# Final normalisation, addition and store: per batch inside the second gated stage, or in four groups after it

## The diff under test

The final statistics (`f_stats`), inverse root (`f_root`), normalisation (`f_normalised`) and addition (`f_added`) go by batch (two tiles) instead of by four tiles, and in the last layer they stand inside the steps of the gated stage. VectorE does the statistics of batch b-1 and the normalisation of batch b-2 at the end of step b, GpSimd the root of batch b-1 and the sum of batch b-3 at the end of iteration b. The result is stored in eight pieces instead of four. For that, the last layer's loops on GpSimd and VectorE are written out instead of running as hardware loops.

```diff
-        PARTS = 4
+        PARTS = BATCH
...
@@ block.gpsimd
+                def f_root(b):
+                    here = slice(b * UPS, (b + 1) * UPS)
+                    pool.wait_ge(f_var, b + 1)
+                    inverse_root(f_rstd[:, here], f_st2[:, here, 1]).then_inc(f_rstd_ready, 1)
+
+                def f_added(b):
+                    here = slice(b * UPS, (b + 1) * UPS)
+                    pool.wait_ge(f_normed, b + 1)
+                    G.tensor_tensor(f_y[:, here, :], f_y[:, here, :], x1[:, here, :], ALU.add).then_inc(f_ready, 1)
...
-                with pool.Fori(0, BATCH - 3) as b:
-                    pool.wait_ge(attn_added, l * STEPS_B + b * UPS + 4 * UPS)
-                    c_read(m1 + b + 3)
-                    stream_out(b + 3)
-                    rstds(m1 + b + 3)
-
-
-            for f in range(PARTS + 1):
-                if f < PARTS:
-                    here = slice(f * TILES // PARTS, (f + 1) * TILES // PARTS)
-                    pool.wait_ge(f_var, f + 1)
-                    inverse_root(f_rstd[:, here], f_st2[:, here, 1]).then_inc(f_rstd_ready, 1)
-                if f >= 1:
-                    here = slice((f - 1) * TILES // PARTS, f * TILES // PARTS)
-                    pool.wait_ge(f_normed, f)
-                    G.tensor_tensor(f_y[:, here, :], f_y[:, here, :], x1[:, here, :], ALU.add).then_inc(f_ready, 1)
+                if l < DEPTH - 1:
+                    with pool.Fori(0, BATCH - 3) as b:
+                        pool.wait_ge(attn_added, l * STEPS_B + b * UPS + 4 * UPS)
+                        c_read(m1 + b + 3)
+                        stream_out(b + 3)
+                        rstds(m1 + b + 3)
+                else:
+                    pool.wait_ge(attn_added, (l + 1) * STEPS_B)
+                    for b in range(BATCH - 3):
+                        c_read(m1 + b + 3)
+                        stream_out(b + 3)
+                        rstds(m1 + b + 3)
+                        if b >= 1:
+                            f_root(b - 1)
+                        if b >= 3:
+                            f_added(b - 3)
+                    for b in range(BATCH - 3, BATCH):
+                        f_root(b - 1)
+                        f_added(b - 3)
+
+            f_root(BATCH - 1)
+            for b in range(BATCH - 3, BATCH):
+                f_added(b)
...
@@ block.vector
+                def f_stats(b):
+                    here = slice(b * UPS, (b + 1) * UPS)
+                    dve.wait_ge(xc_ready, DEPTH * STEPS_C + b + 1)
+                    stats([xc[:, i] for i in range(here.start, here.stop)], f_st6[:, here], f_st2[:, here],
+                          own=False).then_inc(f_var, 1)
+
+                def f_normalised(b):
+                    dve.wait_ge(f_rstd_ready, b + 1)
+                    for i in range(b * UPS, (b + 1) * UPS):
+                        ins = normalised(f_y[:, i], xc[:, i], i, f_st2, f_rstd)
+                    ins.then_inc(f_normed, 1)
...
-                with dve.Fori(0, BATCH - 3) as b:
-                    c_step(m1 + b, b, 3)
-                for b in range(BATCH - 3, BATCH):
-                    c_step(m1 + b, b, BATCH - 1 - b)
-
-            dve.wait_ge(xc_ready, (DEPTH + 1) * STEPS_C)
-            for f in range(PARTS + 1):
-                ...
+                if l < DEPTH - 1:
+                    with dve.Fori(0, BATCH - 3) as b:
+                        c_step(m1 + b, b, 3)
+                    for b in range(BATCH - 3, BATCH):
+                        c_step(m1 + b, b, BATCH - 1 - b)
+                else:
+                    for b in range(BATCH):
+                        c_step(m1 + b, b, min(3, BATCH - 1 - b))
+                        if b >= 1:
+                            f_stats(b - 1)
+                        if b >= 2:
+                            f_normalised(b - 2)
+
+            f_stats(BATCH - 1)
+            f_normalised(BATCH - 2)
+            f_normalised(BATCH - 1)
```

## What the kernel has to compute

```python
x = x + _layernorm(_L0_attn_ref(_layernorm(x), ...))     # linear attention
x = x + _layernorm(_L0_ffn_ref(_layernorm(x), ...))      # what the change touches is the last line's outer part

def _layer(x, wqkv, qs, ksc, wo, lg, lb, w1, b1, w2, b2):   # DEPTH = 2 layers
    ...                                       # local attention, x = x + o @ wo
    h = shift_token(x)
    h = (h - mu) / jnp.sqrt(var + 1e-05) * lg + lb
    h = h @ w1 + b1
    a, g = jnp.split(h, 2, axis=-1)
    h = a * jax.nn.gelu(g, approximate=False)
    x = x + h @ w2 + b2
    return x
```

## The kernel as it stood

| what | before |
|---|---|
| median of 3 runs | 615.8 us (615.31 to 615.96) |
| the profiled execution's own time, and its span | 610.76 us, 609.0 us |
| one step of the loop of the second gated stage (VectorE's gating at 566.51 and at 571.37) | 4.85 us |
| TensorE busy from 565 to 575 us (overlapping matmuls merged) | 10.00 of 10.00 us |
| VectorE, ScalarE, GpSimd busy in the same stretch | 6.23, 5.12, 3.98 us |
| GpSimd's copy of a batch for streaming in the loop, L402 (start 566.91) | 0.40 us |
| the same in straight-line code, L401 | 0.61 us |
| last addition of the stage, start | 593.18 us |
| TensorE's granted clock from 594 to 596, 596 to 598 and 598 to 600 us (1.00 is full speed; its last matmul ends at 593.14) | 1.00, 0.60, 0.50 |
| DMA of one of four result groups, issue to landing | 2.3 us |

### Profiler output for the unedited kernel

The page is one execution under the profiler, slowest core; times in us unless marked ns, Lnnn a source line. Parts: engine busy times, 40 slices in busy tenths (PEclk is TensorE's granted clock), DMA queues, the critical chain, the costliest instruction groups (busy, mean ns, idle before and its releaser), DMA issues.

```text
span 609.0 us, 14037 instructions
## 1 busy us (share of the span) xinstructions
PE 517.0 (85%) x5376; PEld 365.0 (60%) x5376; DVE 467.9 (77%) x898; ACT 340.8 (56%) x786; POOL 383.2 (63%) x286
## 2 busy tenths in 40 slices
PE   1379999999975899999998689769999999878980
PEld 0246666656552466767776578536677777656870
DVE  4745688877767899999997246389999999934646
ACT  1225545554521677878786354357777878654520
POOL 3999667778113668877887233068678788833306
PEclk9859999999995999999999999989999999998995
DMA  7101000000000000000000200100000000000002
GB/s 191 36 7 34 1 3 2 1 2 1 2 2 0 2 2 1 2 3 2 2 2 2 70 0 1 24 16 3 1 2 2 3 1 2 1 2 2 0 0 69
DMA packets 12024, 7.57 MB, mean 12 GB/s; under 512 B 3986, under 2 KB 11580, under 8 KB 11964
## 3 DMA queue, kind: packets, MB, share of 16 engines
q1 hardware_dynamic: 11964, 6.74, 4.0%
HBM read 5.69 MB, written 1.05 MB: 11 GB/s over the span
## 4 chain that ended last, share of the span: by engine, by line
POOLq 50%; issue 36%; POOL 11%; DVE 2%; PE 1%; ACT 0%; DVEq 0%; ACTq 0%
POOLq L407 27%; POOLq L479 18%; POOL xc L495 2%; POOL rstd L396 2%; POOLq L395 2%; POOL a_rn L406 2%; POOLq L469 2%; POOLq L494 1%; DVE b_qk_rot L744 1%; POOL a_rn L408 1%; DVE b_ra L966 1%; POOL f_rstd L396 1%; POOL c_rstd L396 1%; POOL f_y L534 1%; POOL x_rstd L396 1%
## 5 line engine op out<-in xcount | busy, mean ns | idle before, releaser
L406 POOL TENSOR_TENSOR b_rn<-b_ss,power 128x16 f32<-128x16 f32 x32 | 93.5, 2922 | 60.8 <-DVE b_ss L959 60.8
L477 POOL TENSOR_TENSOR b_vb<-b_v,power 64x512 f32<-64x512 f32 x64 | 115.0, 1796 | 11.8 <-issue 10.3
L406 POOL TENSOR_TENSOR a_rn<-a_ss,power 128x64 f32<-128x64 f32 x8 | 84.4, 10546 | 21.2 <-DVE a_ss L797 21.2
L1270 PE MATMUL wide<-b_wqkv,hT 128*128 128x512 f32 x128 | 72.5, 659 | 10.0 <-DVE b_ra L744 8.5
L661 ACT ACTIVATE b_p<-wide,b_mx 128x128 f32<-128x128 f32 x256 | 69.3, 389 | 5.5 <-DVE b_mx L982 5.5
L744 DVE TENSOR_TENSOR b_qk_rot<-b_ra,b_rn 128x1024 f32<-128x1024 f32 x32 | 60.6, 1895 | 0.5 <-POOL b_rn L408 0.4
L1434 PE MATMUL wide<-c_hT,c_w 128*128 128x256 f32 x192 | 50.9, 403 | 5.5 <-ACT c_hT L716 5.0
L565 ACT ACTIVATE a_exp<-wide,feat_bias 128x1024 f32<-128x1024 f32 x32 | 35.6, 1114 | 31.1 <-PE wide L1127 30.6
L1148 PE MATMUL wide<-a_f 64*128 64x128 f32 x768 | 52.6, 285 | 0.0
L1148 PEld LDWEIGHTS wide<-a_f 64*128 64x128 f32 x768 | 46.7, 192 | 6.7 <-issue 5.5
L744 DVE TENSOR_TENSOR a_S<-wide,causal 128x1024 f32<-128x1024 f32 x32 | 39.1, 1222 | 10.8 <-PE wide L1148 10.7
(11 more groups left out here) (144 smaller groups left out, 1170.1 us busy)
## 6 DMA issues: line engine op xcount, KB each, us to landing
b_wqkv<-L_ffn_wqkv SPq DMA_DIRECT2D x2, 768.0 KB, 4.8
result<-f_y SPq DMA_DIRECT2D x4, 256.0 KB, 2.3
c_w<-L_ffn_w SPq DMA_DIRECT2D x4, 170.5 KB
x<-L_attn_x SPq DMA_DIRECT2D x1, 512.0 KB, 5.3
b_wo<-L_ffn_wo SPq DMA_DIRECT2D x2, 256.0 KB, 5.5
x<-L_attn_x SPq DMA_DIRECT2D x1, 384.0 KB, 3.6
masks_f<-c_masks SPq DMA_DIRECT2D x1, 256.0 KB, 2.8
c_w<-L_ffn_w SPq DMA_DIRECT2D x2, 128.0 KB
```

Of the source, the lines that this page charges most:

```text
L406: G.tensor_tensor(out, x, power[:, 0:1].broadcast_to(list(out.shape)), ALU.pow)
L477: G.tensor_tensor(b_vb[here, u, :, 0:DIM], b_v[here, at, :, 0:DIM], zero, ALU.add).then_inc(vb_sb, 1)
L1270: return T.matmul(out, hT[:, i // UPS % 2, at:at + P], b_wqkv[:, a * INNER:(a + 1) * INNER], start=True, stop=True)
```

## Timing with the edit

Change in run time: +0.53%.

Over 20 executions of each kernel the median went from 615.54 us to 619.26 us; the ratio of the times is 1.0053, with a 95% interval of 1.0034 to 1.0073 (it is taken over the executions and is not the quotient of the two medians, 1.0060). The change made the kernel slower by about half a per cent.

The account below looks back on a forecast made before the run. The prediction took a circle between TensorE and VectorE, 4.85 us a step, to bound the gated stage's loop. A loss of 11.8 us there less 6.4 us gained in the tail gave 5.4 us slower: 621.2 us, between 615.5 and 626.5.

Parts of the forecast that it names:

- The transposes of three batches come late, by 3.3, 3.3 and 4.1 us: Gated-stage loop: GpSimd's copy would wait behind the final root, delaying batches 5, 6 and 7; the last has a sum in front.
- The stalled step had been summed to 8.2 us: Gated-stage loop: transposes through gating, addition, statistics, root and copy to the next transposes, 8.2 us instead of 4.85 us.
- 1.1 us more for the normalisation of batch 7: Gated stage, VectorE: this normalisation would wait behind extra VectorE work for about 1.1 us more.
- TensorE stands for 3 to 4 us in each stalled step, and the clock may add up to 3 us: Gated stage: TensorE idle 3 to 4 us per late step; a lower granted clock could add up to 3 us on top.
- The sum of the loss was 11.8 us: Gated stage: late transposes plus the later normalisation of batch 7 would cost 11.8 us, without any clock loss.
- The tail gets 6.4 us shorter: After the last addition: only short pieces left, about 9 us instead of 15.4 us to the span's end, gaining 6.4 us.
- Net 5.4 us, 621.2 us: Whole kernel: loss of 11.8 us less gain of 6.4 us, 5.4 us slower, so 621.2 us; slower given 0.81.
- The other side, that the statistics or the root fall into idle time and the copy is not held: Gated stage: copy held less than read, only about 1 us lost, 610.4 us in all; any faster result given 0.13.
- A circle between TensorE and VectorE limits the loop: Second gated stage's loop before the change: these two engines waiting on each other set the step of 4.85 us; GpSimd has slack.

## Review

### Why the prediction of a slower kernel was right, and which terms were mis-sized

In this part "the stage" is the last layer's gated stage, from the start of its first addition into `xc` to the start of its last one (30.34 us before, 41.72 us after), and "the tail" is the time from there to the end (15.8 and 8.5 us).

**The cause.** The kernel became slower because GpSimd's copy of the next batch for TensorE's transposes stood, in program order, behind a final root (the inverse root of the final normalisation) that can't start before VectorE's addition and statistics of the same step. Three times TensorE waited for that copy: 2.80, 2.81 and 3.48 us, 9.1 us together; in the kernel before no matmul had waited there, only a weight load twice, for 0.15 us. Moving only the root and the sum behind the copy, with every instruction of the final part still inside the stage, took the stage from 41.72 to 32.62 us and the whole from 619.3 to 610.6 us. Making GpSimd wait for the addition, with no final work at all in the stage, lengthened it by 3.3 us. Writing the loops out, with nothing else changed, did nothing to the time (ratio 0.9998, 0.9971 to 1.0025; stage 30.07 us).

It is a matter of order, not of load. GpSimd was busy 3.98 of 10 us in the steps before the change. The Trainium skill ("TensorE: Matmul & The Clock Gate", section "Architectural detail: the array is 16× 32×32, not 1× 128×128") has GpSimd as strictly first in, first out on each of its Q7 cores. By that rule a waiting root holds every later copy, and the trace agrees: GpSimd idle for 1.80 us ahead of the root, and the copy 1.0 us after the root's start.

**Point by point.**

- *The transposes of three batches come late, by 3.3, 3.3 and 4.1 us, 10.7 us together.* Number and place were right, the size 1.6 us too large. Measured against the 4.79 us that a step takes with only the loops written out, the three steps took 2.82, 2.82 and 3.50 us more (7.61, 7.61, 8.29), 9.1 us. The stalled step had been summed to 8.2 us; the terms measured are 3.55 us from transposes to gating (3.9 were taken), 1.59 us to the end of the addition (1.6), 0.80 us for statistics and handover (0.90), 1.0 us for the root (1.04) and 0.66 us for copy and handover (0.75). The term most off is the first. It was read in the hardware loop of the kernel before. The kernel with only the loops written out has 3.55 us there too, with no stall at all (580.75 - 577.20), so it isn't the stall that shortens it: in the written-out code the matmuls behind the transposes start after 0.27 instead of 0.38 us, and the gating follows the start of the last matmuls ahead of it by 0.21 instead of 0.36 us. Why is not shown.
- *1.1 us more for the normalisation of batch 7.* From addition to the transposes of that normalised batch it took 2.30 instead of 1.54 us: 0.8 us.
- *TensorE stands for 3 to 4 us in each stalled step, and the clock may add up to 3 us.* It stood for 2.8 to 3.5 us. The clock was kept out of the sum and its loss came once. TensorE's last matmul before the third stall ended at 587.57 us and the next started at 591.05 us, 3.48 us later; from 592 to 594 us the granted clock was 0.50, that is 1.2 GHz. From the transposes to the gating it then took 5.23 us instead of 3.55, 1.7 us more. After the two stalls of 2.80 and 2.81 us it stayed at 1.00. The Trainium skill ("TensorE: Matmul & The Clock Gate", section "Part 1: The HAM clock gate") has an idle array fall to half rate until activity releases it; the trace agrees in the third stall, with its 0.50, while through the first two it shows 1.00.
- *The sum of the loss was 11.8 us.* Measured 9.1 + 0.8 + 1.7 = 11.6 us against the kernel with only the loops written out, 11.4 us against the kernel before. The total was near because the stalls were taken too long by 1.6 us and the clock was left out with 1.7 us: two errors that cancelled, which is luck.
- *The tail gets 6.4 us shorter.* It got 7.3 us shorter. About 9 us had been counted from the end of the last addition, although the terms named for it come to 8.5 us (0.9 for statistics, two roots of 1.0, a sum of 0.7, three more of 0.7 and 2.8 for the store); it took 8.1 us. What was left of the error is the last store: from the last sum's end to the span's end passed 2.3 us for the 128 KB piece, not the 2.8 us of the 256 KB piece that had been taken over.
- *Net 5.4 us, 621.2 us.* The two stages of the traces give 11.4 - 7.3 = 4.1 us, the medians 3.7 us, 619.3 us in all. Of the 1.7 us to the forecast 0.9 us is the tail, 0.4 us the stage and 0.4 us the difference between the two traces and the medians.
- *The other side, that the statistics or the root fall into idle time and the copy is not held.* This did not happen, since both start only after the addition. A kernel in which the root stands behind the copy does get there: 610.6 us, close to the 610.4 us named for that case. The nearness is luck again: the stage lost 2.3 us and not 1 us (32.62 - 30.34), and the tail gained 7.3 us and not 6.4 us.
- *A circle between TensorE and VectorE limits the loop.* No run shows this as the limit. TensorE was busy for 10.00 of 10.00 us in the loop, and with the loops written out a step took 4.79 us in which none of its matmuls waited. The forecast needed only that a late copy would stop TensorE, and that held.

**VectorE's extra work** is a term of its own, mostly hidden here. In the changed kernel only 0.8 us of it showed, since TensorE waited for the copy anyway. With the copy free it cost 2.6 us, and nothing (stage 30.06 us) once it stood in VectorE's two waits of the step. The kernel with both reorderings, 606.9 us (ratio 0.9864, 0.9817 to 0.9912), shows that the aim of the change, a shorter tail, was sound: the loss was all in where the instructions stood.

### What to carry to other kernels

When work moves into a pipelined stage, don't ask how busy its engine is but what stands behind it in that engine's order: an instruction that waits for the end of a step, put ahead of one that starts the next step, closes a new circle, and its length (here 7.6 us against 4.8 us) becomes the step. Lag the added work by one step and put it behind the instruction that others wait for, in a stretch where the trace shows the engine idle. Slack of one engine hides a second mistake, so look again at the waits after the first is mended.

### What was not expected of the hardware

The clock's reaction to nearly equal stalls was very unequal. In the last layer nothing happened after 2.80 and 2.81 us without a matmul, and after 3.48 us the clock was at half and 1.7 us were lost. It is not the length of the stall alone: in the first layer's gated stage of the same trace a stall of only 2.67 us, after TensorE had been busy for 0.97 of the 2.00 us from 346 to 348, had the clock at 0.50 before it was over.

```profile
349.00:350.00 1.00, 0.00 (x0) 0.00 (x0) 0.13 (x1) 0.00 (x0) 0.89 (x2) 0.50 0.95 351
350.66 0.69 PE L1456 MATMUL bank<-ident,c_hn 128*128 128x128 f32 x2 [2.67 <-DVE c_hn L776]
```

In the trace of the kernel with root and sum behind the copy the same stall (2.67 us, after 0.98 of 2.00 us busy) ends at 351.10 us with the clock at 1.00, from 350 to 352 us. So the third stall of the last layer, 0.7 us longer than the others by one 128x256 sum on GpSimd, lost 1.7 us more by the clock, but that the sum was the reason for it is not shown; no run took the sum alone away.
